# Splitting rotated q and k into bf16 parts after the transpose instead of before it

**Trace summary.** The page is one execution under the profiler, slowest core; times in us unless marked ns, Lnnn a source line. Parts: engine busy times, 40 slices in busy tenths (PEclk is TensorE's granted clock), DMA queues, the critical chain, the costliest instruction groups (busy, mean ns, idle before and its releaser), DMA issues.

```text
span 1279.0 us, 23641 instructions
## 1 busy us (share of the span) xinstructions
PE 1117.2 (87%) x7040; PEld 671.0 (52%) x7072; DVE 885.5 (69%) x1972; ACT 589.7 (46%) x908; POOL 350.5 (27%) x572
## 2 busy tenths in 40 slices
PE   1698999889997899989989899997998889998897
PEld 0564333368764433347876433334886553333786
DVE  7768788456586788645757788855567778883565
ACT  3542565634353455653325255564334436556332
POOL 5223221213333222212424311222242321112233
PEclk9989999999988999999999899999999999999999
DMA  6281000000229000000025500000011910000002
GB/s 167 75 104 21 2 2 2 18 17 5 64 59 99 2 2 3 2 18 17 21 82 66 59 2 2 2 10 18 9 50 53 111 14 2 2 2 18 17 18 66
DMA packets 49968, 41.82 MB, mean 33 GB/s; under 512 B 9824, under 2 KB 49312, under 8 KB 49824
## 3 DMA queue, kind: packets, MB, share of 16 engines
q1 hardware_dynamic: 49824, 40.08, 17.7%
HBM read 19.74 MB, written 4.19 MB: 19 GB/s over the span
## 4 chain that ended last, share of the span: by engine, by line
PE 63%; DVE 17%; issue 8%; ACT 4%; DMA 3%; SPq 2%; POOL 2%; another core or an unknown queue 0%; DVEq 0%; ACTq 0%; POOLq 0%
PE ps_main L1233 16%; PE ps_acc L1489 10%; PE ps_acc L1233 9%; PE ps_spare L1300 9%; PE ps_main L1469 6%; DVE mxa L1021 5%; PE ps_spare L1233 4%; DMA qs<-qkT 2%; DVE mxb L1021 2%; ACT pexp L855 2%; PE ps_spare L1304 1%; PE ps_spare L1322 1%; DVE rb L991 1%; PE ps_spare L1271 1%; SPq L554 1%
## 5 line engine op out<-in xcount | busy, mean ns | idle before, releaser
L855 ACT ACTIVATE pexp<-ps_main 128x1024 f32<-128x1024 f32 (+3 forms) x384 | 294.6, 810 | 206.5 <-PE ps_main L1469 203.3
L1021 DVE TENSOR_REDUCE mxa<-ps_spare 128x1 f32<-128x512 f32 (+3 forms) x432 | 272.8, 666 | 59.9 <-PE ps_spare L1300 31.3
L1300 PE MATMUL ps_spare<-ks,qs 96*128 96x512 bf16 (+3 forms) x768 | 228.7, 335 | 47.3 <-DVE mxa L1021 27.2
L707 POOL TENSOR_SCALAR_AFFINE_SELECT pexp<-pexp 128x256 f32<-128x256 f32 x256 | 103.5, 411 | 435.8 <-ACT pexp L855 434.8
L1469 PE MATMUL ps_main<-qs,ks 99*128 99x512 bf16 (+3 forms) x768 | 182.6, 326 | 10.0 <-ACT pexp L855 9.5
L1300 PEld LDWEIGHTS ps_spare<-ks,qs 96*128 96x128 bf16 x768 | 72.2, 98 | 225.6 <-DVE mxa L1021 128.8
L1489 PE MATMUL ps_acc<-pexp,vt 128*32 128x512 f32 (+3 forms) x1536 | 163.1, 498 | 6.2 <-POOL pexp L707 6.1
L715 POOL TENSOR_TENSOR gu_lo<-sgm,gu_hi 128x512 fp32r<-128x512 f32 x64 | 83.0, 1297 | 209.3 <-ACT gu_hi L875 208.8
L1021 DVE TENSOR_REDUCE mxb<-ps_spare 128x1 f32<-128x384 f32 (+3 forms) x176 | 109.9, 640 | 32.5 <-PE ps_spare L1304 32.3
L875 ACT ACTIVATE gu_hi<-sgm 128x512 fp32r<-128x512 f32 x64 | 40.5, 632 | 165.4 <-DVE sgm L1214 156.1
L697 POOL TENSOR_TENSOR hd_lo<-sgf,hd_hi 128x512 fp32r<-128x512 f32 x48 | 61.8, 1287 | 139.8 <-ACT hd_hi L809 139.8
(11 more groups left out here) (200 smaller groups left out, 2229.4 us busy)
## 6 DMA issues: line engine op xcount, KB each, us to landing
xr<-in_L_attn_x_dram SPq DMA_DIRECT2D x100, 128.0 KB, 2.2
qs<-qkT SPq DMA_DIRECT2D x96, 128.0 KB, 7.2
out_dram<-x SPq DMA_DIRECT2D x16, 256.0 KB, 2.5
ks<-qkT SPq DMA_DIRECT2D x48, 64.0 KB, 5.6
stage_w<-in_L_attn_w_dram SPq DMA_DIRECT2D x4, 512.0 KB, 6.1
stage_w<-in_L_attn_w_dram SPq DMA_DIRECT2D x1, 1024.0 KB, 6.3
stage_w<-in_L_ffn_gate_w_dram SPq DMA_DIRECT2D x1, 704.0 KB, 6.1
stage_w<-in_L_ffn_up_w_dram SPq DMA_DIRECT2D x1, 704.0 KB, 7.4
```

Of the source, the lines that this page charges most:

```text
L707: nc.gpsimd.affine_select(out=v, in_=v, compare_op=ALU.is_ge, fill=0.0, base=0, pattern=[[0, 2], [1, P]], channel_multiplier=-1)\
L855: nc.scalar.activation(pexp[:, n % 4, :, 0:w], ps_main[:, 2 * pr:2 * pr + 2, 0:w], ACT.Exp, scale=SCALE).then_inc(exp_done.sem, 1)
L1021: last = nc.vector.reduce_max(dst, ps_spare[:, bank_of(s), 0:nj * kn].rearrange("p (j n) -> p j n", j=nj), AX_X)
L1300: ins = nc.tensor.matmul(o, qs[0:SROWS, g * GH + j, qt * P:(qt + 1) * P], ks[0:SROWS, g, k0:k0 + kn], start=True, stop=not diag, skip_grou ...
```

**Old kernel.**

| | before |
|---|---|
| device time, median of 3 | 1278.31 us (1277.92 to 1281.0) |
| profiled execution: time, span | 1280.82 us, 1279.0 us |
| PE busy | 1117.2 us (87%) |
| DVE busy | 885.5 us (69%) |
| ACT busy | 589.7 us (46%) |
| POOL busy | 350.5 us (27%) |
| chain that ended last, by engine | PE 63%, DVE 17%, issue 8%, ACT 4%, DMA 3%, SPq 2%, POOL 2% |

**Reference program.**

```python
x = L0_attn_x                      # 4 x 1024 x 256, f32
xn = _layernorm(x, axis=-1)
# attention part of s
h = _rmsnorm(xn, attn_norm_w)
q = (h @ w_q).reshape(b, l, 16, 16)
k = (h @ w_k).reshape(b, l, 4, 16)
v = (h @ w_v).reshape(b, l, 4, 16)
q = _apply_rope(q, cos, sin)
k = _apply_rope(k, cos, sin)
logits = jnp.einsum('bqhd,bkhd->bhqk', q, jnp.repeat(k, 4, axis=2)) * scale   # causal
attn = jax.nn.softmax(logits, axis=-1)
...                                # value product, w_o, top-2 of 8 experts
g = silu(ffn(xn))                  # ternary weights, 704 wide: down(silu(gate) * up)
x = x + s * g
```

**Patch.** The rotated tile stays in f32 (`rb`, now four slots deep) and TensorE transposes it once, as three blocks of 128 columns (the third overlaps the second by 64 columns and ends in k). The split is made on the transposed values: ScalarE writes the high part from PSUM, VectorE the rest `rr`, ScalarE the middle part, VectorE the low part. The bf16 copies and subtractions ahead of the transpose and the nine bf16 transposes go. `qkT` holds nine blocks rather than eight, and the DMAs read k from the upper 64 partitions of each part's third block. In the lines left out here the semaphores are declared, the `parts` buffer makes way for `rr`, and the waits for a free spare bank name `pr_done`.

```diff
@@ SyncE: stacking
-                            row = kp % 2 * NKV * HD
-                                sp.dma_start(ks[r, :, x], qkT[row:row + NKV * HD, 6 + kp // 2, x])\
+                                sp.dma_start(ks[r, :, x], qkT[P - NKV * HD:P, 3 * kp + 2, x])\
-                            sp.dma_start(qs[r, a * QH:(a + 1) * QH, x], qkT[:, 2 * qp + a, x])\
+                            sp.dma_start(qs[r, a * QH:(a + 1) * QH, x], qkT[:, 3 * qp + a, x])\
@@ GpSimd: rope
-                        pool.wait_ge(parts_done.sem, parts_done.at(b, i - 1))
+                        pool.wait_ge(rope_done.sem, rope_done.at(b, i - 1))
@@ ScalarE
-                def take_parts(i):
+                def part_hi(i):
                     act.wait_ge(parts_ps.sem, parts_ps.at(b, i + 1))
-                    t = slice(i * P, (i + 1) * P)
-                    v = ps_spare[:, 1, :].bitcast(BF16).rearrange("p (a t) -> p a t", a=8)
-                    nc.scalar.activation(qkT[:, 0:7, t], v[:, 0:7, :], ACT.Copy)
-                    nc.scalar.activation(qkT[0:NKV * HD, 7, t], v[0:NKV * HD, 7, :], ACT.Copy)\
-                        .then_inc(parts_out.sem, 1)
+                    nc.scalar.activation(qkT[:, 0:3, i * P:(i + 1) * P],
+                                         ps_spare[:, 1, 0:3 * P].rearrange("p (a t) -> p a t", a=3), ACT.Copy)\
+                        .then_inc(phi_done.sem, 1)
+
+                def part_mid(i):
+                    act.wait_ge(pr_done.sem, pr_done.at(b, i + 1))
+                    nc.scalar.activation(qkT[:, 3:6, i * P:(i + 1) * P], rr[:, :, :], ACT.Copy)\
+                        .then_inc(pmid_done.sem, 1)
...
                 for j in range(CHUNKS * FM):
                     c, m = divmod(j, FM)
                     if 1 <= j <= TILES // 2:
-                        take_parts(2 * j - 2)
+                        part_hi(2 * j - 2)
                     if 2 * j + 2 < TILES:
                         take_qkv(2 * j + 2)
+                    if 1 <= j <= TILES // 2:
+                        part_mid(2 * j - 2)
...
                     nc.scalar.activation(sgf[:, j % 2, :], ps_main[:, j % 2, :], ACT.Silu, scale=scale_g[:, m:m + 1])\
                         .then_inc(fsil_done.sem, 1)
                     if 1 <= j <= TILES // 2:
-                        take_parts(2 * j - 1)
+                        part_hi(2 * j - 1)
...
                     nc.scalar.activation(hd_hi[:, j % 2, :], sgf[:, j % 2, :], ACT.Copy).then_inc(fhi_done.sem, 1)
+                    if 1 <= j <= TILES // 2:
+                        part_mid(2 * j - 1)
@@ VectorE: rope
-                        last = nc.vector.tensor_tensor(ra[:, s, :], ra[:, s, :], rb[:, s, :], ALU.add)
-                    link(last)
-                    for n, s in pair:
-                        if i:
-                            dve.wait_ge(parts_ps.sem, parts_ps.at(b, n - 1))
-                        last = nc.vector.tensor_copy(parts[:, s, 0, :], ra[:, s, :])
-                    link(last)
-                    for n, s in pair:
-                        last = nc.vector.tensor_tensor(rb[:, s, :], ra[:, s, :], parts[:, s, 0, :], ALU.subtract)
-                    link(last)
-                    for n, s in pair:
-                        last = nc.vector.tensor_copy(parts[:, s, 1, :], rb[:, s, :])
-                    link(last)
-                    for n, s in pair:
-                        nc.vector.tensor_tensor(parts[:, s, 2, :], rb[:, s, :], parts[:, s, 1, :], ALU.subtract)\
-                            .then_inc(parts_done.sem, 1)
+                        nc.vector.tensor_tensor(rb[:, n % 4, :], ra[:, s, :], rb[:, n % 4, :], ALU.add)\
+                            .then_inc(rope_done.sem, 1)
+
+                def part_rest(i):
+                    dve.wait_ge(phi_done.sem, phi_done.at(b, i + 1))
+                    if i:
+                        dve.wait_ge(parts_out.sem, parts_out.at(b, i))
+                    nc.vector.tensor_tensor(rr[:, :, :], ps_spare[:, 1, 0:3 * P].rearrange("p (a t) -> p a t", a=3),
+                                            qkT[:, 0:3, i * P:(i + 1) * P], ALU.subtract).then_inc(pr_done.sem, 1)
+
+                def part_low(i):
+                    dve.wait_ge(pmid_done.sem, pmid_done.at(b, i + 1))
+                    t = slice(i * P, (i + 1) * P)
+                    nc.vector.tensor_tensor(qkT[:, 6:9, t], rr[:, :, :], qkT[:, 3:6, t], ALU.subtract)\
+                        .then_inc(parts_out.sem, 1)
...
                 for j in range(CHUNKS * FM):
+                    if 2 <= j <= TILES // 2 + 1:
+                        part_low(2 * j - 3)
                     if 2 * j < TILES:
                         rope(2 * j)
+                    if 1 <= j <= TILES // 2:
+                        part_rest(2 * j - 2)
...
                     nc.vector.scalar_tensor_tensor(out=sgf[:, j % 2, :], in0=ps_main[:, 2 + j % 2, :],
                                                    scalar=scale_u[:, m:m + 1], in1=sgf[:, j % 2, :],
                                                    op0=ALU.mult, op1=ALU.mult).then_inc(fh_done.sem, 1)
+                    if 1 <= j <= TILES // 2:
+                        part_low(2 * j - 2)
+                        part_rest(2 * j - 1)
@@ TensorE
                 def turn_parts(i):
-                    pe.wait_ge(parts_done.sem, parts_done.at(b, i + 1))
+                    pe.wait_ge(rope_done.sem, rope_done.at(b, i + 1))
                     if i:
-                        pe.wait_ge(parts_out.sem, parts_out.at(b, i))
-                    o = ps_spare[:, 1, :].bitcast(BF16)
-                    for p in range(3):
-                        for h in range(2):
-                            nc.tensor.transpose(o[:, (2 * p + h) * P:(2 * p + h + 1) * P],
-                                                parts[:, i % 2, p, h * P:(h + 1) * P], identb[:, :])
-                        row = p % 2 * NKV * HD
-                        last = nc.tensor.transpose(o[row:row + NKV * HD, (6 + p // 2) * P:(7 + p // 2) * P],
-                                                   parts[:, i % 2, p, NH * HD:QK], identb[:, :])
+                        pe.wait_ge(pr_done.sem, pr_done.at(b, i))
+                    for n, at in enumerate((0, P, QK - P)):
+                        last = nc.tensor.transpose(ps_spare[:, 1, n * P:(n + 1) * P], rb[:, i % 4, at:at + P],
+                                                   ident[:, :])
                     last.then_inc(parts_ps.sem, 1)
...
                     three(ps_main[:, j % 2, :], fgate, xnT, w_of, x_of, range(KD),
                           without="a" if whole else None).then_inc(fg_ps.sem, 1)
+                    if 1 <= j <= TILES // 2:
+                        turn_parts(2 * j - 2)
                     if 2 * j + 2 < TILES:
                         project(2 * j + 2)
                     for s in early[j][0]:
                         spare_step(s)
-                    if 1 <= j <= TILES // 2:
-                        turn_parts(2 * j - 2)
```

More of the change, by code:

```diff
@@ L279, in build @@
         ((qkT,), (hmT_hi, hmT_lo)) = shared(
-            [("qkT", [P, 8, L], BF16)],
+            [("qkT", [P, 9, L], BF16)],
             [("hmT_hi", [P, KD, L], F32R), ("hmT_lo", [P, KD, L], F32R)])
-        ((ao, ot), (qk, ra, rb, parts)) = shared(
+        ((ao, ot), (qk, ra, rb, rr)) = shared(
             [("ao", [P, TILES, D], F32), ("ot", [P, 2, CH], F32)],
-            [("qk", [P, 2, QK], F32), ("ra", [P, 2, QK], F32), ("rb", [P, 2, QK], F32),
-             ("parts", [P, 2, 3, QK], BF16)])
+            [("qk", [P, 2, QK], F32), ("ra", [P, 2, QK], F32), ("rb", [P, 4, QK], F32),
+             ("rr", [P, 3, P], F32)])
         low_row = sgf[0:1, 0, 0:P]
@@ L319, in build @@
         rb_done = count("rb_done", TILES)
-        parts_done = count("parts_done", TILES)
+        rope_done = count("rope_done", TILES)
+        phi_done = count("phi_done", TILES)
+        pr_done = count("pr_done", TILES)
+        pmid_done = count("pmid_done", TILES)
         parts_ps = count("parts_ps", TILES)
@@ L980, in rope @@
                     pair = ((i, 0), (i + 1, 1))
-                    if i:
-                        dve.wait_ge(parts_done.sem, parts_done.at(b, i))
+                    if i >= 4:
+                        dve.wait_ge(parts_ps.sem, parts_ps.at(b, i - 2))
                     for n, s in pair:
@@ L986, in rope @@
                         dve.wait_ge(qkv_out.sem, qkv_out.at(b, n + 1))
-                        for dst, src in zip(blocks(rb[:, s, :]), blocks(qk[:, s, :])):
+                        for dst, src in zip(blocks(rb[:, n % 4, :]), blocks(qk[:, s, :])):
                             dst, src = (v.rearrange("p a (e two) h -> p a e two h", two=2) for v in (dst, src))
@@ L1283, in bank_free @@
                     if n == 0:
-                        pe.wait_ge(parts_out.sem, parts_out.at(b, TILES))
+                        pe.wait_ge(pr_done.sem, pr_done.at(b, TILES))
                     elif n >= 2:
@@ L1570, in _ @@
```

(2 more changed lines are left out.)

**Predicted.** The prediction took VectorE's loop making q and k as the bound; per batch -3.0, twice +1.4 and +2.6 were put at parts 2.5 to 3.5 us later, about 3.2 in each of four batches: 1291 us, range 1277 to 1301.

**After the run.** Slower: a run takes 0.88% more time than it did.

| | before | after |
|---|---|---|
| device time, median | 1278.12 us (1275.9 to 1281.0) | 1290.83 us (1289.07 to 1291.71) |
| ratio to before, 95% interval | | 1.0088 (1.0069 to 1.0108) |
| profiled execution: span | 1279.0 us | 1288.5 us |
| PE busy | 1117.2 us | 1087.3 us |
| DVE busy | 885.5 us | 870.9 us |

A forecast was written before the change was run, and what follows sets the result against it.

The forecast's parts named there:

- What bounds the stage: Making q and k: VectorE's loop, not TensorE, bounds; score matmuls wait for stacking DMAs, landing at 406.87 us before the change.
- the last tile's parts: End of split in each of four batches: parts end about 2.5 to 3.5 us later, the DMAs too, about 3.2.
- -3.0: First iteration of each batch's VectorE loop: no split yet, so 3.0 us less.
- twice +1.4: Two full iterations per batch: each grows from 7.39 to 8.8 us, +1.4 us each.
- +2.6: After each batch's last add: two rounds of split, 10.4 us in all, where 7.8 stood, +2.6 us.
- the idle time: VectorE waiting per iteration: about 1.4 us for ScalarE's copy and silu, another 0.75 before the second tile's low part.
- the four subtractions: VectorE per pair of tiles: four added subtractions of 384 columns, 0.58 us each, 2.3 us.
- Two rounds of split after the last add: End of each batch's split: about 5.2 us each, 10.4 in all, against 7.8 before.
- ScalarE's middle part: ScalarE's copy ahead of its silu: VectorE's next product waits, idle about 1.4 us with the handovers.
- The counter-case: VectorE's loop: handovers hide, iteration under 7.2 us, stacks land about 2 us earlier per batch, 1270 us; faster by over 0.3%: 0.17.

**Why the prediction met the time although one link of it was wrong.**

**The main cause.** The change costs 12.7 us (1278.12 to 1290.83 us) because the first chunk's fourth tile of q and k parts is ready 1.6 to 3.0 us later in each batch; GpSimd's subtraction beside VectorE's steps is what makes it late, as it comes 2.6 to 2.8 us earlier with that subtraction cut short. The DMAs that stack these parts are one stream, 30 to 31 us from the first issue to the thirtieth landing in both kernels. Its later start makes the stacks land 2.0 to 3.3 us later, which the first score matmuls wait for. In the profiled executions, 9.5 us apart, the second to fourth batch take 2.8, 2.6 and 3.4 us more, 8.8 in all, and behind the landing they last as long as before within 0.7 us. Two runs show it by the start alone: with the change left as it is, and only the stacking DMAs issued part by part as high, middle and low become ready, the kernel took 1273.1 us; the old kernel with only that start held back by 2.2 to 3.1 us took 1293.1 us.

**What bounds the stage: right.** The prediction said that the scores wait for the stacking DMAs, and these for VectorE's loop of rotation and split, not for TensorE. The six transposes fewer per tile took TensorE's busy time from 1117.2 to 1087.3 us, and the kernel became slower.

**Which tile counts: wrong.** The prediction took the last tile's parts as the event that the landing follows at a fixed distance, and forecast them about 3 us later. They ended within 0.55 us of where they had been, counted from the batch's start, and the distance grew instead (in the second batch from 16.4 to 18.8 us). The old kernel's chain of waits, from which the prediction read this, shows the last copy, SyncE's issues behind it and one long DMA; it does not show that earlier transfers stood ahead of that DMA (the first chunk's last landed at 395.9 us, 5.4 us after the second chunk's first issue). So too with the change: the second chunk's twelve DMAs found the first chunk's transfers still under way; in the second batch they were issued from 391.8 us on, while the last of the first chunk landed at 399.2 us. The event that counts is the fourth tile, some 12 us earlier (379.7 against 391.7 us). The landing still came later by 2.0 to 3.3 us, where 3.2 was forecast: the size was met by luck, through another tile's delay. With GpSimd's subtraction cut short the last tile's parts ended 2.1 to 3.0 us earlier than in the old kernel, and the landing stayed within 0.7 us of the old kernel's.

**The terms of the sum: mis-sized.** As the prediction lists them, -3.0, twice +1.4 and +2.6, the terms give 2.4 us in a batch and 1288 us in all, not the 3.2 and 1291 that it forecast. The first iteration has no split to do and was to give back 3.0 us; in the second batch the second add of rotations came 4.89 us after the first where it had been 7.39 us, so 2.5. Each further iteration was to take 8.8 us and took 7.59: the idle time was there nearly as forecast (1.24 us before the product, 0.59 before the second low part, where 1.4 and 0.75 were put), and the four subtractions took 3.0 us where 2.3 were put, as one of them met GpSimd's. But a pair's sine products, which the prediction left as they were, fell from 2.96 to 1.29 us (128 columns: 574 to 311 ns), and in the trace GpSimd's cosine products and subtraction no longer stand beside most of them. Two rounds of split after the last add were put at 10.4 us and took 9.98, 2.2 more than the old kernel. Together, -2.5, twice +0.2 and +2.2, the last tile comes out near zero, not 2.5 to 3.5 us later.

**Why the fourth tile is late.** After the rotation's add it waits for the other pair's round of split, a rotation, and its own round; in the second batch its parts are ready 13.2 us after the add, and the add ends 12.8 us after the batch's first copy of q and k. The old kernel had finished its split on VectorE 3.0 us after the add, and the parts were ready 8.1 us after it, but the add ended at 14.9 us: the earlier add gives back 2.1 us of the 5.0 that the longer way costs. The prediction put the delay on ScalarE's middle part, which stands ahead of the silu and makes VectorE idle. That idle time is real and costs nothing: with the middle part moved behind the silu, VectorE's idle time before the product fell from 5.4 to 0.7 us in a batch and the kernel took 1289.6 us. VectorE then only came earlier to the low part, and none of the low parts that met GpSimd's subtraction ended before it. What does cost is this meeting: with GpSimd's subtraction cut from 512 to 64 columns in these steps (the down projection then leaves its result out), the low part fell from a mean of 803 to 553 ns, the fourth tile's parts came 2.6 to 2.8 us earlier and the kernel took 1278.1 us, the old time. In the second batch the pieces add up: up to the fourth tile's end, two low parts took 0.56 us each instead of 1.39 and 1.40, and a pair of adds 1.01 instead of 1.98, together 2.6 us. This fits the Trainium skill, "SBUF — State Buffer", section "Who interferes with whom": a VectorE instruction with two SBUF inputs contends with a GpSimd instruction that reads SBUF, and one with a single SBUF input, outside VectorE's two-port modes, does not. The trace agrees: the low part, with two SBUF inputs, took 1.40 us and ended 0.41 us after GpSimd's subtraction, while the rest, with one input in PSUM, took 0.56 us beside GpSimd's product.

**The counter-case.** It was that the handovers hide, an iteration stays under 7.2 us, and the kernel gets faster, 1270 us. The iteration with GpSimd's subtraction cut was 6.76 us (361.92 to 368.68), and the kernel then was as fast as the old one; with the stream started part by part it reached 1273.1 us with the iterations of the change. So a gain over the old kernel is to be had with the new split, but by an earlier start of the DMAs: the last tile's earlier end, on which the counter-case counted, brought the landing no further than the old kernel's.

**What stays open.** No run took the contention away without leaving out some of GpSimd's work, and none gave the old kernel the same short subtraction; its sine products stand beside that subtraction, so it might have gained too, and 1278.1 us does not say how the two splits compare without it. The two profiled executions are 9.5 us apart and the medians 12.7; the profiled one of the old kernel is near the slow end of its range (1280.82 us, of 1275.9 to 1281.0). Of the 9.5 us, 1.4 lie ahead of the first batch's first copy of q and k; the old kernel with the DMAs held back shows the same 1.4 us, so they do not come from the change, and their cause is not known. Of the first batch only this is known: its landing is 2.2 us later too, and the exponentials of its scores begin no later (83.0 us after the first copy of q and k, 83.1 before); the old kernel waited there for VectorE, whose 16-column cast took 3.54 us, and the new one, past that cast, waits for the DMAs at that point.

**What to carry to other kernels.**

Where DMAs queue up behind each other, look at what starts the stream, not at the last piece that joins it: compare first issue to last landing in both traces, and if it is the same, the start is what moved the landing. Splitting work over engines that wait for each other lets it be issued piece by piece; move the consumers (here the DMAs of the high parts) to the earlier events as well, or the longer chain is all that is left of the change. Before blaming an idle time, ask what the engine would meet if it came earlier: an idle time that ends at the same meeting is free.

**What the runs showed of the hardware.**

- The stacking DMAs of 128 KB and 64 KB in turn, each from SBUF into 16 partitions of SBUF, land 1.75 us apart by pairs in the second batch of the old kernel, 112 GB/s (196,608 bytes in 1.75 us), while they are issued every 0.64 us. The Trainium skill, "SBUF — State Buffer", section "Door 1: The DMA port swizzle", states 104 GB/s measured and about 109 GB/s as the limit for partitions 0 to 15, as they reach only four ports. The 112 GB/s of this trace lie slightly above that limit; no run here changed the number of partitions.
- A VectorE cast of 16 columns took 3.54 us in the old kernel, beside a GpSimd filling of three rows of `ks` that took 3.51 us; both ended within 0.1 us of each other. The timelines of VectorE and of GpSimd, 94 to 106 us:

```profile
97.88 3.54 DVE L1036 CAST mpart<-mres 128x16 bf16<-128x16 f32 x1
```

```profile
97.86 3.51 POOL L682 MEMSET ks<- 3x4096 bf16 x1 [0.29 <-POOL hd_lo L697]
```
